# Two mixture layers on one core: slots named by the search, mixing matrices built slot by slot

## The edit

The search keeps the weight (`best`) and, with `max_index`, the token number of each slot; 32 small matmuls lay both out by slot (`entry`), and no rank is computed. `gather` spreads the token numbers of a sequence over all partitions with one bf16 matmul and compares them with the partition's own token, reading PSUM. The expert outputs are kept as they come out, in `eo_all`, with no DMA. `combine` builds for each group of 4 sequences and each expert one matrix of 128 slots by 256 tokens, with the weight in it, in one VectorE operation, and adds its products in 4 row groups of 32 rows, each into its own bank. GpSimd takes the rounding copy in `gather` from ScalarE. The loops of `gather` and `combine` become straight code. In the rotary layer VectorE copies the first transposed tile before its second reciprocal, not after it. Removed lines of `gather` and `combine`, which stand above, are left out of the diff.

```diff
-        weight = sb("weight", [128, NH, NB, E])
-        place = sb("place", [128, NH, NB, E])
-        slot = sb("slot", [128, CAP])
+        entry = sb("entry", [128, 2, NQ, E])
+        of_expert = sb("of_expert", [128, NG, E, CAP], BF16)
+        of_batch = sb("of_batch", [128, BG, 128], BF16)
+        iota, place = sb("iota", [128, N]), sb("place", [128, NH])
...
-            eo_all = mid.enter_context(nc.sbuf_tensor(tag + "eo_all", [128, NB, NJ, D], F32))
-            eo = [mid.enter_context(nc.sbuf_tensor(tag + f"eo{u}", [128, NB * CAP // 128, D], F32)) for u in range(2)]
-            moved = mid.enter_context(semaphores(nc, tag, "moved0 moved1"))
+            eo_all = mid.enter_context(nc.sbuf_tensor(tag + "eo_all", [128, NQ, E, D], F32))
...
+    weight = sb("weight", [128, NH, NB, E])
     left = [sb(f"left{n}", [128, NG, N]) for n in range(2)]
-    best = [sb(f"best{n}", [128, 8]) for n in range(NG)]
-    chosen, count, ones = sb("chosen", [128, NG, N]), sb("count", [128, NG, N]), sb("ones", [128, N])
-    ranked = sb("ranked", [128, NG, N])
+    best, pos, token = sb("best", [128, NG, CAP]), sb("pos", [128, NG, CAP], U32), sb("token", [128, NG, CAP])
+    owns, lies = sb("owns", [128, E]), sb("lies", [128, BG])
     W = [ctx.enter_context(nc.psum_tensor(tag + f"W{g}", [128, 512], F32)) for g in range(NG)]
-    P = [ctx.enter_context(nc.psum_tensor(tag + f"P{g}", [128, 512], F32)) for g in range(NG)]
-    s = ctx.enter_context(semaphores(nc, tag, "low exped link weighed turned back"))
+    C = ctx.enter_context(nc.psum_tensor(tag + "C", [128, 2, NQ, E], F32))
...
-        for g in range(NG):
-            pe.wait_ge(s["back"], g + 1)
-            for half in range(NH):
-                last = nc.tensor.transpose(P[g][:, 128 * half:128 * half + 128], ranked[:, g, 128 * half:128 * half + 128],
-                                           ident[:, :])
-            last.then_inc(s["turned"], 1)
+        pe.wait_ge(s["placed"], 1)
+        for k, of in enumerate((token, best)):
+            for g in range(NG):
+                for b in range(BG):
+                    rows = slice(CAP * (b % BQ), CAP * (b % BQ) + CAP)
+                    last = nc.tensor.matmul(C[rows, k, (BG * g + b) // BQ, :], of[:, g, :], ident[:, E * b:E * b + E],
+                                            start=True, stop=True)
+        last.then_inc(s["listed"], 1)
...
-        nc.vector.memset(ones[:, :], 1.0)
+        dve.wait_ge(s["loaded"], 32)
+        nc.vector.tensor_copy(of_batch[:, :, :], lies[:, :].rearrange("p (b a) -> p b a", a=1).broadcast_to([128, BG, 128]))
...
         for r in range(CAP // 8):
+            eight = slice(8 * r, 8 * r + 8)
             for g in range(NG):
-                last = nc.vector.max(best[g][:, :], left[r % 2][:, g, :])
+                last = nc.vector.max(best[:, g, eight], left[r % 2][:, g, :])
             link(last)
             for g in range(NG):
-                last = nc.vector.match_replace(left[1 - r % 2][:, g, :], best[g][:, :], left[r % 2][:, g, :], -1.0)
+                last = nc.vector.max_index(pos[:, g, eight], best[:, g, eight], left[r % 2][:, g, :])
+                if r + 1 < CAP // 8:
+                    last = nc.vector.match_replace(left[1 - r % 2][:, g, :], best[:, g, eight], left[r % 2][:, g, :], -1.0)
             link(last)
-        link(nc.vector.tensor_scalar(chosen[:, :, :], left[(CAP // 8) % 2][:, :, :], 0.0, None, ALU.is_lt))
+        nc.vector.tensor_copy(token[:, :, :], pos[:, :, :]).then_inc(s["placed"], 1)
+        dve.wait_ge(s["placed"], 1)
         for g in range(NG):
-            last = nc.vector.tensor_tensor_scan(count[:, g, :], ones[:, :], chosen[:, g, :], 0.0, ALU.mult, ALU.add)
-        link(last)
-        for g in range(NG):
-            nc.vector.tensor_tensor(ranked[:, g, :], count[:, g, :], chosen[:, g, :], ALU.mult).then_inc(s["back"], 1)
-        for g in range(NG):
-            dve.wait_ge(s["turned"], NG + g + 1)
-            for half in range(NH):
-                tiles = place[:, half, BG * g:BG * (g + 1), :].rearrange("p b e -> p (b e)")
-                nc.vector.tensor_copy(tiles, P[g][:, 128 * half:128 * half + 128])
-
-
-def is_in_slot(nc, out, place, slot, half, b, E, CAP):
-
-    at = place[:, half, bass.ds(b, 1), :].rearrange("p a (e b) -> p (a e) b", b=1).broadcast_to([128, E, CAP])
-    all_slots = slot[:, :].rearrange("p (a c) -> p a c", a=1).broadcast_to([128, E, CAP])
-    return nc.vector.tensor_tensor(out, at, all_slots, ALU.is_equal)
+            nc.vector.tensor_tensor(of_expert[:, g, :, :],
...
+    hot = [[sb(f"hot{u}{half}", [128, E * CAP], F32R) for half in range(NH)] for u in range(2)]
+    XH, XL, TK = ([bank(n + str(u)) for u in range(2)] for n in ("XH", "XL", "TK"))
...
     @blk.gpsimd
     def _(pool):
...
+        for b in range(NB):
+            need(pool, s["got"], b - 1)
+            nc.gpsimd.tensor_copy(xs_hi[b % 2][:, :, :], xn_all[:, 2 * b:2 * b + NH, :]).then_inc(s["hi"], 1)
+            pool.wait_ge(s["hi"], b + 1)
+            nc.gpsimd.tensor_tensor(xs_lo[b % 2][:, :, :], xn_all[:, 2 * b:2 * b + NH, :],
+                                    xs_hi[b % 2][:, :, :].bitcast(F32), ALU.subtract).then_inc(s["lo"], 1)
+        for e in range(weights.EARLY):
+            weights.split_low(pool, e, e)
 
     @blk.scalar
     def _(act):
...
+        for e in range(weights.EARLY):
+            weights.split_high(act, e, 0)
+        for b in range(NB):
+            act.wait_ge(s["got"], b + 1)
+            nc.scalar.copy(xg_hi[:, :, b, :], XH[b % 2][:, :].rearrange("p (e c) -> p e c", c=CAP)).then_inc(s["outh"], 1)
+            nc.scalar.copy(xg_lo[:, :, b, :], XL[b % 2][:, :].rearrange("p (e c) -> p e c", c=CAP)).then_inc(s["outl"], 1)
 
     @blk.vector
     def _(dve):
...
+        for b in range(NB):
+            dve.wait_ge(s["listed"], b + 1)
+            need(dve, s["got"], b - 1)
+            for half in range(NH):
+                last = nc.vector.tensor_scalar(hot[b % 2][half][:, :], TK[b % 2][:, :], place[:, half:half + 1], None, ALU.is_equal)
+            last.then_inc(s["hot"], 1)
 
     @blk.tensor
     def _(pe):
...
-            if not (isinstance(e, int) and e == 0):
-                v, = values(sp, e)
-                sp.wait_ge(s["eo"], v)
-                move_rows(sp, eo, eo_all, moved, CAP, (u - 1) % UNROLL, i - 1 if u == 0 else i)
...
             dve.wait_ge(s["y"], e + 1)
-            n = half_count(e, u, i)
-            need(dve, moved[f"moved{u % 2}"], 64 * (n - 1))
-            nc.vector.tensor_copy(eo[u % 2][:, :, :], Y[u % 2][:, :].rearrange("p (t d) -> p t d", t=ST)).then_inc(s["eo"], 1)
+            nc.vector.tensor_copy(eo_all[:, :, bass.ds(e, 1), :].rearrange("p q a d -> p q (a d)"),
+                                  Y[u % 2][:, :].rearrange("p (t d) -> p t d", t=ST)).then_inc(s["eo"], 1)
...
+def combine(nc, tag, ctx, x, iota, entry, eo_all, E, CAP, BQ, NQ):
+
+    RING = 8
+    mix = [ctx.enter_context(nc.sbuf_tensor(tag + f"mix{n}", [128, N], F32)) for n in range(RING)]
+    Y = [[ctx.enter_context(nc.psum_tensor(tag + f"Y{u}{r}", [128, 512], F32)) for r in range(BQ)] for u in range(2)]
+    s = ctx.enter_context(semaphores(nc, tag, "mix used xadd"))
     blk = ctx.enter_context(nc.Block())
...
 
     @blk.vector
     def _(dve):
...
+        def add(q, r):
+            dve.wait_ge(s["used"], E * (q + 1))
+            tiles = slice(2 * (BQ * q + r), 2 * (BQ * q + r) + NH)
+            nc.vector.tensor_tensor(x[:, tiles, :], x[:, tiles, :], Y[q % 2][r][:, 0:N].rearrange("p (t d) -> p t d", t=NH),
+                                    ALU.add).then_inc(s["xadd"], 1)
+
+        for q in range(NQ):
+            for e in range(E):
+                n = E * q + e
+                need(dve, s["used"], n - RING + 1)
+                nc.vector.tensor_scalar(mix[n % RING][:, :], iota[:, :], entry[:, 0, q, e:e + 1], entry[:, 1, q, e:e + 1],
+                                        ALU.is_equal, ALU.mult).then_inc(s["mix"], 1)
+                if q > 0 and e >= E - 2 * BQ and e % 2 == 0:
+                    add(q - 1, (e - (E - 2 * BQ)) // 2)
+        for r in range(BQ):
+            add(NQ - 1, r)
 
     @blk.tensor
     def _(pe):
...
+        for q in range(NQ):
+            need(pe, s["xadd"], BQ * (q - 1))
+            for e in range(E):
+                n = E * q + e
+                pe.wait_ge(s["mix"], n + 1)
                 for half in range(NH):
...
+                    for r in range(BQ):
+                        rows = slice(CAP * r, CAP * r + CAP)
+                        last = nc.tensor.matmul(Y[q % 2][r][:, D * half:D * half + D], mix[n % RING][rows, 128 * half:128 * half + 128],
+                                                eo_all[rows, q, e, :], start=(e == 0 and half == 0), stop=(e == E - 1 and half == NH - 1))
+                last.then_inc(s["used"], 1)
 
 
...
@@ -1606,10 +1537,12 @@
                     inverse(b, g, 0)
```

(225 more changed lines are left out.)

## What the kernel has to compute

```python
cap = int(s * F_C / e)                                   # 256 * 2 / 16 = 32
scores = softmax(einsum('bsd,ed->bse', hidden, gate_w)).transpose(0, 2, 1)
topk_w, topk_idx = jax.lax.top_k(scores, cap)
x_tok = take_along_axis(hidden[:, None], topk_idx[..., None], axis=2)
h = gelu(einsum('becd,efd->becf', x_tok, Wg)) * einsum('becd,efd->becf', x_tok, Wu)
eo = einsum('becf,edf->becd', h, Wd) * topk_w[..., None]
flat = zeros((b * s, d)).at[flat_idx].add(eo.reshape(-1, d))   # back to the tokens
out = flat.reshape(b, s, d) + shared(hidden)             # a dense gated layer for all tokens
```

## Baseline

| what | value |
|---|---|
| median of 3 runs | 1487.07 us (1485.17 to 1488.95) |
| profiled execution: its time, its span | 1487.27 us, 1485.5 us |
| TensorE busy, mean granted clock | 1279.4 us (86%), 0.955 |
| VectorE busy | 1039.0 us (70%) |
| ScalarE busy | 800.9 us (54%) |
| GpSimd busy | 691.9 us (47%) |
| stages, by the timeline of VectorE and TensorE | mixture 1 from 340 to 592 us, rotary to 1222, mixture 2 to 1475, store to the end |

### Profiler output for the unedited kernel

How to read it: one execution, slowest core, us unless ns; L and a number is a source line. 1 busy time by engine, 2 the same in 40 slices (tenths; PEclk the granted TensorE clock), 3 DMA queues, 4 the chain that set the end, 5 groups by cost and what they waited for, 6 DMA issues and landing times. The chain is left out here.

```text
span 1485.5 us, 36748 instructions
## 1 busy us (share of the span) xinstructions
PE 1279.4 (86%) x11570; PEld 1031.5 (69%) x11570; DVE 1039.0 (70%) x3117; ACT 800.9 (54%) x2338; POOL 691.9 (47%) x713
## 2 busy tenths in 40 slices
PE   3988888987848978699999999999999979659976
PEld 2666666667827867577777777777777768638876
DVE  4888888885684478577666666776676646683485
ACT  2888888882344311576666666666666633254311
POOL 4112222203233244587777777777777743142253
PEclk9999999997979989799999999999999997889988
DMA  4000000000003510200000000000000000004402
GB/s 131 2 0 0 0 0 0 0 1 13 0 22 86 142 35 0 73 2 2 1 0 0 0 0 0 0 0 0 0 0 0 0 6 7 1 21 115 132 16 57
DMA packets 49175, 32.17 MB, mean 22 GB/s; under 512 B 5244, under 2 KB 47517, under 8 KB 49117
## 3 DMA queue, kind: packets, MB, share of 16 engines
q1 hardware_dynamic: 46588, 28.30, 6.8%
q10 hardware_dynamic: 2528, 3.15, 0.7%
HBM read 20.75 MB, written 2.29 MB: 16 GB/s over the span
## 5 line engine op out<-in xcount | busy, mean ns | idle before, releaser
L1493 ACT ACTIVATE b_prob<-b_S,b_shift 128x256 f32<-128x256 f32 x512 | 236.8, 481 | 213.2 <-DVE b_shift L1559 213.2
L1296 POOL TENSOR_TENSOR b_prob<-b_prob,b_r_sum 128x512 f32<-128x512 f32 x256 | 260.8, 1040 | 153.2 <-DVE b_r_sum L1566 152.8
L1559 DVE TENSOR_REDUCE b_shift<-b_S 128x2 f32<-128x512 f32 x256 | 158.8, 682 | 57.9 <-PE b_S L1373 57.9
L1382 PE MATMUL b_K<-identity,b_prob 128*128 128x128 f32 x1024 | 134.4, 277 | 6.5 <-DVE b_o_t L1578 3.4
L299 PE MATMUL a_K<-identity,a_prob 128*128 128x128 f32 x768 | 119.0, 281 | 14.8 <-DVE tokens L556 9.4
L222 POOL TENSOR_TENSOR a_q_lane<-a_qk,a_lane 128x1024 f32<-128x1024 f32 x16 | 30.3, 1893 | 216.9 <-ACT a_qk L392 216.9
L411 ACT ACTIVATE a_prob<-a_prob,a_shift 128x256 f32<-128x256 f32 x256 | 127.7, 499 | 0.0
L1382 PEld LDWEIGHTS b_K<-identity,b_prob 128*128 128x128 f32 x1024 | 111.4, 141 | 21.8 <-issue 12.4
L1397 PE MATMUL b_K<-b_prob_t,b_v 128*64 128x256 f32 x1024 | 124.6, 385 | 1.8 <-DVE b_prob_t L1571 1.8
L410 ACT ACTIVATE a_prob<-a_prob,a_shift 128x128 f32<-128x128 f32 x256 | 103.2, 403 | 39.3 <-DVE a_shift L487 28.0
L1493 ACT ACTIVATION_READ_ACCUMULATOR b_prob<-b_S,b_shift 128x1 f32 x512 | 108.8, 212 | 0.0
(11 more groups left out here) (220 smaller groups left out, 3426.0 us busy)
## 6 DMA issues: line engine op xcount, KB each, us to landing
f_eo_all<-f_eo SPq DMA_DIRECT2D x128, 64.0 KB, 2.0
f_w_w_in<-wg SPq DMA_DIRECT2D x32, 128.0 KB, 2.2
f_w_w_in<-wu SPq DMA_DIRECT2D x32, 128.0 KB, 2.2
f_w_w_down<-wd SPq DMA_DIRECT2D x32, 128.0 KB, 2.2
out<-tokens SPq DMA_DIRECT2D x1, 2048.0 KB, 8.7
a_bias<-a_bias_by_distance SPq DMA_DIRECT2D x32, 32.0 KB
a_bias<-a_bias_by_distance ACTq DMA_DIRECT2D x32, 32.0 KB
b_w_in<-b_wqk SPq DMA_DIRECT2D x1, 768.0 KB, 5.1
```

Of the source, the lines that this page charges most:

```text
L1296: nc.gpsimd.tensor_tensor(prob[at][:, :, :], prob[at][:, :, :], r, ALU.mult).then_inc(s["scaled"], 1)
L1382: last = nc.tensor.transpose(K[i][:, N * kt + 128 * t:N * kt + 128 * t + 128], prob[at][:, t, 128 * kt:128 * kt + 128], ident[:, :])
L1493: last = nc.scalar.activation(prob[at][:, t, :], S[i][:, N * t:N * t + N], ACT.Exp, bias=shift[:, at, t:t + 1], accum_out=total[:, at, t:t ...
L1559: nc.vector.tensor_reduce(shift[:, at, :], S[i][:, :].rearrange("p (t k) -> p t k", t=NH), AX.X, ALU.max, negate=True).then_inc(s["mx"], 1)
```

## Forecast, written ahead of the run

The prediction took VectorE to bound the combine stage and the gather, TensorE the experts and rotary layer. Two layers at 21 us, about 43 us with the rest, gave 1444 us, between 1424 and 1466 us.

## Timing with the edit

New time over old: 0.9379, so faster.

The kernel after takes 1395.91 us (median of 4 runs, 1390.20 to 1399.67) against 1488.01 us before; the ratio is 0.9379, with a 95% interval from 0.9346 to 0.9413, so 92 us are gone. The profiled execution took 1390.20 us with a span of 1388.4 us (1487.27 and 1485.5 us before), and TensorE is busy 1231.9 us (89%).

What follows compares the result with a forecast made beforehand.

Steps and rivals of the forecast that it cites:

- the mixture layers: Both mixture layers: the combine stage was to save 21 us in each, about 43 us with the rest.
- The rotary layer: Rotary layer: stays bound by TensorE, so the new order of VectorE's steps should give at most 2 us.
- The combine stage: Combine stage of each mixture layer: bound by VectorE, to fall from 61 to about 40 us, 21 us saved.
- TensorE's new work: Combine stage: 512 matmuls in row groups, 1024 records at 30 to 50 ns, 31 to 51 us a layer.
- VectorE's new work: Combine stage: 64 operations of 128x256 at 0.39 us, 25 us, about 32 us a layer with 16 adds.
- The start: Start of the combine stage: counted with the last adds inside the expected 40 us, without its own size.
- Gather and route: Mixture layers: gather, bound by VectorE, saves 3 us; route, with index searches and small matmuls, costs 3 us more a layer.
- The danger I named: Combine stage: row groups do not overlap, 125 us a layer in place of 61, time about 1610 us; slower had chance 0.04.

## Looking back

### Why the prediction was right in its direction and wrong in its size

I forecast 1444 us, 43 us less, with at most 1466 and at least 1424; the kernel took 1395.9 us, 92 us less. The change took 63.9 us by its mixture layers and 26.9 us by the order of two VectorE steps in the rotary layer, each measured by a run with that part alone (1424.1 and 1461.1 us against 1488.0). The main cause is the combine stage, which in the profiled executions falls from 62.3 to 32.8 us in the first mixture layer and from 61.9 to 33.3 us in the second. Of the 48 us by which the forecast was too slow, about 26 are the rotary order and about 22 the mixture layers, for which I had counted 42.

**The rotary layer: this step failed.** I had written that the layer stays bound by TensorE, so that the new order should give at most 2 us. It gave 24.8 us in the trace (630.6 to 605.8 us). TensorE's busy share, 590 of 631 us, makes this look right, but a busy engine can still stand at the same place in every round. The list of who waited for whom had two lines of 15 waits each, 9.9 and 9.3 us, in which TensorE waits for VectorE's first copy to empty a bank of PSUM, the memory that takes TensorE's results. That copy stood behind a reciprocal, and the reciprocal behind the fourth exponential of ScalarE (in one round, 1.16 us idle on VectorE, then 0.67 us idle on TensorE). With the copy first, both lines vanish. Their 19.2 us are the larger part of the 24.8 us. TensorE's busy time for the same 5600 records also falls by 8.4 us (590.0 to 581.6), in part because records that meet without a gap overlap (by 0.16 us in one round of the kernel after, where the 0.67 us had been), and its other waits grow by 2.8 us. With the old order put back into the new kernel, both waits return (10.0 and 9.3 us) and the layer takes 632.5 us.

**The combine stage: right mechanism, terms sized wrong.** I expected 61 us to become about 40, since VectorE would have little left and TensorE's new products would run in row groups beside it; 62.3 us became 32.8 in the first layer, 29.5 us less and not 21. Three sizes were off.

- TensorE's new work: I took 30 to 50 ns a record from other 32-row matmuls, 31 to 51 us a layer. It is 28.2 ns and 28.9 us, in one run without a gap. Four row groups at once carry this: with all products in one row group the same records took 216.9 us, part of it because the granted clock was 0.50 in that stretch; in its first 1.92 us, still at 1.00, they took some 0.11 us each. The Trainium skill, "TensorE: Matmul & The Clock Gate", in its part on packing small matmuls, gives 3.07 times as measured for four row tiles with 512 columns; here, with 128 columns, the two runs give an estimated 3.75 times at equal clock, for a shape that the page does not list.
- VectorE's new work: I took 0.39 us for an operation of 128x256 and about 32 us with the adds. The operations follow each other at 0.36 us (46.5 us over 128), and VectorE is busy 27.6 us in the stage, under TensorE's 28.9.
- The start: I gave it little. Before, the first product began 13.7 us after the end of VectorE's last copy of expert outputs (530.81 to 544.52 us), after compares, weighting and transposes; after, 1.7 us (522.92 to 524.62 us).

I had written that VectorE bounds the old stage. That was only a part of it. With its compares left out of the kernel before for 14 of 16 sequences, the old stage still took 54.6 us of 62.3, and TensorE ran its transposes and products back to back at 2.66 us a sequence. Dropping the compares was worth 7.7 us in the first layer. The other 21.8 us came from an earlier start, 11.0 us (12.73 us in that run against 1.70), and from the stretch from the first product to the next layer, 10.8 us (41.90 against 31.12), in which the transposes are gone. These two shares are lengths subtracted between traces; no run has one without the other.

**Gather and route: small errors, both the same way.** I counted 3 us saved in the gather and 3 us lost in the route. The gather's window is 5.6 us shorter: the two compares of a sequence follow each other at 0.69 us each (43.9 us over 64), as I took from the copies that read PSUM. The index searches cost 0.42 us as I took them, and the route is only 1.3 us longer.

**The danger I named did not come.** I put the slower side at 125 us a layer, if the row groups did not overlap. They do; where they could not, the run lost 374 us.

### What to carry to other kernels

Read the list of who waited for whom for the busiest engine, not only its busy share: here waits of 0.6 to 0.7 us that came twice in a batch cost 24.8 us, more than the 19.2 us of their two lines, and moving one line of code took them away. When an engine that works in order has a step that waits for another engine and a step that frees a bank, try the bank first; here that alone gave 26.9 us. And when a stage is rebuilt, take the bounding engine's work out in thought and ask what is next: here the old stage would have given only 7.7 of its 29.5 us, because TensorE with its transposes stood right behind VectorE.

### What I had not expected of the hardware

Matmuls of 32 rows, all in one row group and issued without a pause, began at a granted clock of 1.00, fell to 0.50 after 2.1 us and stayed there to the end of their 216.92 us, although TensorE was never idle in that stretch and had 1.00 in the experts before (450 to 522 us of that run). One run shows this.

Four row groups do not by themselves hold the clock. In the kernel after, the same number of records spread over four groups ran at 1.00 in both layers (28.92 and 29.48 us). With the old rotary order put back into that kernel, the granted clock fell to 0.50 early in both of these stretches and came back to 1.00 while TensorE went on without a pause, and they took 30.50 and 30.49 us. Three windows of the first (start and end, length, busy us of PE, PEld, DVE, ACT and POOL with their instructions, granted clock, DMA share, GB/s):

```profile
528.59:529.60 1.01, 1.01 (x35) 1.01 (x38) 1.01 (x4) 0.00 (x0) 0.00 (x0) 1.00 0.00 0
530.00:533.00 3.00, 3.00 (x64) 3.00 (x64) 2.50 (x8) 0.00 (x0) 0.00 (x0) 0.50 0.00 0
534.00:559.00 25.00, 25.00 (x900) 24.89 (x892) 21.78 (x62) 0.00 (x0) 0.00 (x0) 1.00 0.02 4
```

TensorE had been idle for 2.4 us ahead of each of these stretches, in all three kernels, so that gap does not tell them apart. What decides the clock is open.
